# Triangle update: layer-norm sums over the channels moved from TensorE to VectorE, and twelve instead of eight gate tiles made ahead

### What is the reference?

```python
def _ln(x, g, b):
    m = jnp.mean(x, axis=-1, keepdims=True)
    v = jnp.var(x, axis=-1, keepdims=True)
    return (x - m) / jnp.sqrt(v + EPS) * g + b
a = jax.nn.sigmoid((x @ Wa1 + ba1) * (x @ Wa2 + ba2))
b = jax.nn.sigmoid((x @ Wb1 + bb1) * (x @ Wb2 + bb2))
g = jax.nn.sigmoid(x @ Wg + bg)
z = jnp.einsum('bikc,bkjc->bijc', a, b)          # 16 channels c
return g * (_ln(z, ln2_g, ln2_b) @ Wz + bz)
```

### What does the change do?

The 16 products of `zmean` and the 16 of `zvar` go. VectorE sums the four channels of each `z` bank with a reduction out of PSUM and adds the four sums; it then centres each bank with one instruction that multiplies the sum by -1/16 and adds `z`. The squares are summed by two reductions over 1024 elements in SBUF and one addition, and the square root is asked for by a signal. TensorE starts each bank of `z` as soon as ScalarE has copied that bank's part of `af`, and no longer waits for all four. `LEAD` goes from 8 to 12: the second of the three groups of gate tiles is made in `bank_v`, which ScalarE empties for it; the groups left for the stretch of the last products go from six to five. ScalarE interleaves the first gates with the squares.

```diff
-LEAD = 8
+LEAD = 12
...
@@ units of the banks @@
-("ab", 16), ("zmean", 1), ("z", 4), ("zvar", 3), ("gate", TILES - LEAD)])
+("ab", 16), ("z", 4), ("lead", 4), ("gate", TILES - LEAD)])
...
@@ -930,14 +930,9 @@
                         c = 4 * u + j
                         last = tr(A(n)[:, N * j:N * j + N], abt[:, c, :], ident)
                     last.then_inc(act_full.sem, 1)
-                n = VU("zmean")
-                pe.wait_ge(act_done.sem, act_done.emptied(b, AU("af", 3)))
-                pe.wait_ge(vec_done.sem, vec_done.free(b, n))
-                for c in range(C):
-                    last = mm(V(n)[:, 0:N], af[:, N * c:N * c + N], bf[:, N * c:N * c + N], start=c == 0, stop=c == C - 1)
-                last.then_inc(vec_full.sem, 1)
                 for u in range(4):
                     n = VU("z", u)
+                    pe.wait_ge(act_done.sem, act_done.emptied(b, AU("af", u)))
                     pe.wait_ge(vec_done.sem, vec_done.free(b, n))
                     for j in range(4):
                         c = 4 * u + j
@@ -948,8 +943,7 @@
                 def gates(banks, units, done, full, n):
 
 
-                    for j in range(4):
-                        pe.wait_ge(done.sem, done.free(b, units + j))
+                    pe.wait_ge(done.sem, done.free(b, units + 3))
                     for j in range(4):
                         row = slice(32 * j, 32 * j + 1)
                         mm(banks(units + j)[:, :], ones[row, :], bc(bgs[row, :], 1, 4), start=True, stop=False,
@@ -963,15 +957,8 @@
 
                 pe.wait_ge(bias_ready.sem, bias_ready.at(b, 1))
                 gates(A, AU("lead", 0), act_done, act_full, 0)
-                n = VU("zvar")
-                pe.wait_ge(vec_done.sem, vec_done.free(b, n + 2))
-                for c in range(C):
-                    if c % 4 == 0:
-                        pe.wait_ge(zsq_ready.sem, zsq_ready.at(b, c // 4 + 1))
-                    last = mm(V(n)[:, 0:N], ident, z2[:, N * c:N * c + N], start=c == 0, stop=c == C - 1)
-                last.then_inc(vec_full.sem, 3)
-                for n in range(1, LEAD // 4):
-                    gates(A, AU("lead", 4 * n), act_done, act_full, n)
+                gates(V, VU("lead", 0), vec_done, vec_full, 1)
+                gates(A, AU("lead", 4), act_done, act_full, 2)
                 for u in range(4):
                     n = AU("znt", u)
                     pe.wait_ge(zn_ready.sem, zn_ready.at(b, u + 1))
@@ -1204,19 +1191,39 @@
                 for u in range(4):
                     act.wait_ge(act_full.sem, act_full.full(b, AU("af", u)))
                     nc.scalar.activation(af[:, TILE * u:TILE * u + TILE], A(AU("af", u))[:, :], ACT.Copy).then_inc(act_done.sem, 1)
-                for u in range(4):
+
+                def z_squares(u):
                     at = slice(TILE * u, TILE * u + TILE)
                     act.wait_ge(vec_done.sem, vec_done.emptied(b, VU("z", u)))
                     nc.scalar.activation(z2[:, at], za[:, at], ACT.Square).then_inc(zsq_ready.sem, 1)
-                for g in range(LEAD):
-                    if g == 4:
-                        n = VU("zvar")
-                        act.wait_ge(vec_full.sem, vec_full.full(b, n + 2))
-                        nc.scalar.activation(root[:, :], V(n)[:, 0:N], ACT.Sqrt, bias=sm[:, 63:64], scale=1.0 / C)\
-                            .then_inc(root_got.sem, 1)
-                    act.wait_ge(act_full.sem, act_full.full(b, AU("lead", g)))
-                    nc.scalar.activation(tile_rows(big1, g), A(AU("lead", g))[:, :].rearrange("p (e n) -> p e n", e=2), ACT.Sigmoid)\
-                        .then_inc(act_done.sem, 1)
+
+                def lead(g):
+
+                    if g // 4 == 1:
+                        n = VU("lead", g % 4)
+                        act.wait_ge(vec_full.sem, vec_full.full(b, n))
+                        nc.scalar.activation(tile_rows(big1, g), V(n)[:, :].rearrange("p (e n) -> p e n", e=2),
+                                             ACT.Sigmoid).then_inc(vec_done.sem, 1)
+                    else:
+                        n = AU("lead", g if g < 4 else g - 4)
+                        act.wait_ge(act_full.sem, act_full.full(b, n))
+                        nc.scalar.activation(tile_rows(big1, g), A(n)[:, :].rearrange("p (e n) -> p e n", e=2),
+                                             ACT.Sigmoid).then_inc(act_done.sem, 1)
+
+                lead(0)
+                z_squares(0)
+                z_squares(1)
+                lead(1)
+                z_squares(2)
+                z_squares(3)
+                lead(2)
+                lead(3)
+                roots[0] += 1
+                act.wait_ge(root_ask.sem, root_ask.at(b, roots[0]))
+                nc.scalar.activation(root[:, :], root[:, :], ACT.Sqrt, bias=sm[:, 63:64], scale=1.0 / C)\
+                    .then_inc(root_got.sem, 1)
+                for g in range(4, LEAD):
+                    lead(g)
                 for u in range(4):
 
                     act.wait_ge(act_full.sem, act_full.full(b, AU("znt", u)))
@@ -1730,18 +1737,22 @@
                         dve.wait_ge(vec_full.sem, vec_full.full(b, n))
                         dst = abt[:, :, 16 * (k - 2):16 * (k - 2) + 16].rearrange("p n (j l) -> p l j n", l=4)
                         v.tensor_copy(dst, V(n)[:, :].rearrange("p (l j n) -> p l j n", l=4, j=4)).then_inc(vec_done.sem, 1)
-                n = VU("zmean")
-                dve.wait_ge(vec_full.sem, vec_full.full(b, n))
-                link_done(ts(tq[:, :], V(n)[:, 0:N], 1.0 / C, None, ALU.mult), n)
+
                 for u in range(4):
                     n = VU("z", u)
                     dve.wait_ge(vec_full.sem, vec_full.full(b, n))
-                    tt(z[:, 4 * u:4 * u + 4, :], V(n)[:, :].rearrange("p (c j) -> p c j", j=N), bc(tq[:, :], 1, 4), ALU.subtract)\
-                        .then_inc(vec_done.sem, 1)
-                roots[0] += 1
-                dve.wait_ge(root_got.sem, root_got.at(b, roots[0]))
-                v.reciprocal(tu[:, :], root[:, :]).then_inc(vec_done.sem, 3)
-                dve.wait_ge(vec_done.sem, vec_done.emptied(b, VU("zvar", 2)))
+                    link(red((tu if u else tq)[:, :], V(n)[:, :].rearrange("p (c j) -> p j c", j=N), AX.X, ALU.add))
+                    if u:
+                        link(tt(tq[:, :], tq[:, :], tu[:, :], ALU.add))
+                for u in range(4):
+                    stt(z[:, 4 * u:4 * u + 4, :], bc(tq[:, :], 1, 4), -1.0 / C,
+                        V(VU("z", u))[:, :].rearrange("p (c j) -> p c j", j=N), ALU.mult, ALU.add).then_inc(vec_done.sem, 1)
+                for u in range(2):
+                    dve.wait_ge(zsq_ready.sem, zsq_ready.at(b, 2 * u + 2))
+                    link(red((sbc if u else tu)[:, :], z2[:, 1024 * u:1024 * u + 1024].rearrange("p (c j) -> p j c", j=N),
+                             AX.X, ALU.add))
+                tt(root[:, :], tu[:, :], sbc[:, :], ALU.add).then_inc(root_ask.sem, 1)
+                inverse_root(tu[:, :], N)
                 for u in range(4):
                     at = slice(32 * u, 32 * u + 32)
                     tt(z2.rearrange("p (j c) -> p c j", c=C)[:, :, at], z[:, :, at], bc(tu[:, at], 1, C), ALU.mult)\
```

More of the change, by code:

```diff
@@ L136 @@
             ("inv1", 8), ("p1", 32), ("zh", 4), ("inv2", 8), ("p2", 16),
-            ("x2t", 32), ("abx", 8), ("af", 4), ("lead", LEAD), ("znt", 4), ("zz", 32)])
+            ("x2t", 32), ("abx", 8), ("af", 4), ("lead", 8), ("znt", 4), ("zz", 32)])
 VU = Units([("s2", 1), ("s2w", 1), ("s1t", 1), ("group", 2), ("s2t", 1), ("rows_gn", 1), ("xft", 4), ("sbc", 1), ("gram", 1), ("rh", 4), ("sc", 2), ("wh", 8), ("u", 2), ("bsum", 1), ("fy", 4), ("inv0", 16), ("mean", 1), ("y", 16),
             ("rows", 2), ("turned", 4), ("o0", 2), ("var0", 1), ("inv1", 16), ("zh", 4), ("hc", 2), ("hm", 4), ("o1", 2), ("var1", 1),
-            ("inv2", 16), ("p2", 16), ("gn2", 1), ("bias", 2), ("ab", 16), ("zmean", 1), ("z", 4), ("zvar", 3), ("gate", TILES - LEAD)])
+            ("inv2", 16), ("p2", 16), ("gn2", 1), ("bias", 2), ("ab", 16), ("z", 4), ("lead", 4), ("gate", TILES - LEAD)])
 CHUNKS = (4, 5, 6, 7, 0, 1, 2, 3)
@@ L232, in bc @@
     return v.to_broadcast(shape)
-DVE_STEPS = 58
+DVE_STEPS = 68
 def build(nc, x, const, places, cols, vec, proj, kernels_dram, out):
@@ L329, in build @@
         dve_step, table_ready, dc_set, squared_y = sig("dve_step", DVE_STEPS), sig("table_ready", 1), sig("dc_set", 1), sig("squared_y", TILES)
-        root_ask, root_got = sig("root_ask", 6), sig("root_got", 9)
+        root_ask, root_got = sig("root_ask", 7), sig("root_got", 9)
         x_in = [sig(f"x_in{j}", 16) for j in range(8)]
```

### Where does the old version spend its time?

One profiled execution on the slowest core, in us unless ns is written; L12 is line 12 of the kernel. 1 busy time (PEld: TensorE's weight loads), 2 busy tenths in 40 slices (PEclk: granted clock), 3 DMA queues, 4 the chain that ended last, 5 costly groups with the idle time before them and its releaser, 6 DMA issues.

```text
span 899.9 us, 19310 instructions
## 1 busy us (share of the span) xinstructions
PE 769.2 (85%) x7348; PEld 537.6 (60%) x7348; DVE 539.0 (60%) x1004; ACT 453.3 (50%) x890; POOL 77.3 (9%) x64
## 2 busy tenths in 40 slices
PE   5979999788978956899889999997798896778994
PEld 4748785455754643388667688653566464535883
DVE  5975436676757797625610624558476659954464
ACT  4843526525642776444368343462456147943541
POOL 0000000000100000004620000000011000000166
PEclk9989999899999988999989999997999899989997
DMA  8757000004960000014468900000099100000044
GB/s 240 231 232 315 1 1 2 1 1 78 182 119 0 15 1 1 1 48 141 188 226 301 376 1 2 2 1 0 4 172 181 23 1 3 1 1 1 1 181 193
DMA packets 41584, 78.09 MB, mean 87 GB/s; under 512 B 1425, under 2 KB 34449, under 8 KB 35089
## 3 DMA queue, kind: packets, MB, share of 16 engines
q1 hardware_dynamic: 39184, 60.03, 18.6%
q0 software_dynamic: 2304, 16.78, 10.2%
HBM read 56.61 MB, written 20.19 MB: 85 GB/s over the span
## 4 chain that ended last, share of the span: by engine, by line
PE 54%; issue 24%; DVE 15%; POOL 3%; ACT 2%; DMA 1%; POOLq 0%; DVEq 0%; SPq 0%; ACTq 0%
PE bank_v L763 4%; PE bank_v L788 4%; PE bank_v L681 3%; PE bank_v L510 3%; PE bank_a L478 3%; PE bank_a L533 3%; POOL big L1247 3%; PE bank_v L960 3%; PE bank_a L510 2%; PE bank_v L439 2%; PE bank_a L494 2%; PE bank_v L455 2%; DVE big L1689 2%; DVE bn L1579 2%; PE bank_a L663 2%
## 5 line engine op out<-in xcount | busy, mean ns | idle before, releaser
L1247 POOL TENSOR_TENSOR big<-big 128x512 f32<-128x512 f32 x44 | 63.1, 1460 | 338.6 <-DVE big L1755 338.6
L881 PE MATMUL bank_a<-cst,big 128*128 128x128 f32 x256 | 43.3, 309 | 27.1 <-DVE big L1689 25.7
L1755 DVE TENSOR_TENSOR big<-bank_a,big 128x512 f32<-128x512 f32 x64 | 40.9, 682 | 36.3 <-PE bank_a L992 36.2
L1149 ACT ACTIVATE big<-bank_a,gs 128x512 f32<-128x512 f32 x64 | 38.8, 689 | 35.1 <-PE bank_a L494 35.1
L881 PEld LDWEIGHTS bank_a<-cst,big 128*128 128x128 f32 x256 | 32.0, 157 | 39.8 <-issue 21.6
L1652 DVE COPY h1w<-bank_v 128x512 f32<-128x512 f32 x64 | 41.3, 686 | 24.1 <-PE bank_v L788 23.8
L1240 POOL DMA_DIRECT2D big<-x x16 | 14.0, 875 | 479.4 <-DVE big L1658 479.4
L1124 ACT ACTIVATE za<-big 128x512 f32<-128x512 f32 x64 | 40.2, 629 | 27.1 <-DVE big L1563 13.0
L1228 ACT ACTIVATE big<-bank_v 128x512 f32<-128x512 f32 x48 | 28.7, 597 | 41.5 <-PE bank_v L960 41.5
L960 PEld LDWEIGHTS bank_v<-wgs,big 128*128 128x128 f32 x384 | 43.8, 192 | 9.1 <-issue 9.1
L960 PE MATMUL bank_v<-wgs,big 128*128 128x128 f32 x384 | 46.1, 278 | 0.0
(11 more groups left out here) (395 smaller groups left out, 1734.8 us busy)
## 6 DMA issues: line engine op xcount, KB each, us to landing
big<-x SPq DMA_DIRECT2D x16, 1024.0 KB, 16.5
big<-x POOLq DMA_DIRECT2D x16, 1024.0 KB, 8.2
out<-big SPq DMA_DIRECT2D x16, 1024.0 KB, 3.9
za<-x SPq DMA_DIRECT2D x16, 512.0 KB, 4.1
zb<-x SPq DMA_DIRECT2D x16, 512.0 KB, 4.5
head_tables<-big SPq DMA_DIRECT2D x1, 3328.0 KB, 29.2
big<-head_tables SPq DMA_DIRECT2D x1, 3328.0 KB, 13.0
col<-cols SPq DMA_DIRECT2D x1, 933.0 KB, 4.9
```

The costliest lines, as they stand in the source:

```text
L881: last = tr(A(n)[:, N * j:N * j + N], big2[:, at:at + N], ident)
L1247: tt(dst, dst, tile_rows(big1, g), ALU.add).then_inc(out_pool.sem, 1)
L1755: tt(tile_rows(big1, k), A(n)[:, :].rearrange("p (e n) -> p e n", e=2), tile_rows(big1, k), ALU.mult)\
```

### How fast was the old version?

| | before |
|---|---|
| median of three runs | 909.44 us (906.97 to 913.13) |
| the profiled execution's own time | 901.65 us |
| its span | 899.9 us |
| TensorE matmul busy | 769.2 us (85%) |
| VectorE busy | 539.0 us (60%) |
| ScalarE busy | 453.3 us (50%) |
| GpSimd busy | 77.3 us (9%) |
| mean granted TensorE clock | 0.944 of full speed |
| chain that ended last | PE 54%, issue 24%, DVE 15%, POOL 3% |

### Did it help?

Change in run time: -0.81%.

| | before | after |
|---|---|---|
| median | 906.97 us (901.86 to 913.13, 13 runs) | 898.24 us (891.2 to 904.21, 13 runs) |
| the profiled execution's own span | 899.9 us | 889.5 us |
| ratio of the runs, 95% interval | | 0.9919 (0.9893 to 0.9946) |

The ratio is worth 906.97 x 0.0081 = 7.3 us; the two medians lie 8.7 us apart. Behind this table, a difference between two kernels is taken from their ratios to the kernel before, unless it says that it comes from a trace.

What follows compares the result with a forecast made beforehand. TensorE was taken to bound z to the last products; 2.6 us there and 1.4 us behind gave 4.0 us per batch element, 8.0 us in all. Allowing for slower reductions, 7 us was taken: 902.5 us, range 897.5 to 908.0.

Steps and rivals of the forecast that it cites:

- the two sums: Between z and the last products: removing TensorE's sums over channels saves 7.5 us for each batch element.
- The net of 2.6 us up to the last products: Last products start 2.6 us earlier: sums and earlier z start save 7.5 and 0.5, gates and waits cost 4.6 and 0.8.
- The 0.8 us of waits for banks: Ahead of the last products: TensorE's waits for banks take about 0.8 us off the saving.
- VectorE was quick enough: Condition before centring: at 0.7 us a bank, centring ends near 393.8 us, as before, allowing 4.0 us for each element.
- The moved group of gates: One more group of gates ahead of the last products costs 4.6 us and brings 1.4 us behind.
- 1.4 us for each element behind: Stretch behind the last products' start: one group fewer carries gates, 4.3 us instead of 5.7 us, bringing 1.4 us.
- The pace of a group without gates: Behind the last products' start: VectorE and its banks set 4.3 us for a group of four tiles.
- the quick case: Whole kernel: VectorE's reductions are quick enough, saving 4.0 us for each batch element, 8.0 us in all.
- a slower one of 5.6 us: Whole kernel: reductions at 1.05 us a bank make TensorE wait for bank_v, leaving 2.8 us for each batch element.
- The way to a slower kernel that the forecast named: Reductions well over 1.4 us a bank stall TensorE and lower its clock, ending near 915 us; slower by over 1%: 0.06.

### Why was the prediction right?

The forecast was 902.5 us from 909.44 us, 7 us less; the median is 898.24 us, and the ratio of 0.9919 (0.9893 to 0.9946) says 7.3 us less (8.7 us by the medians). The main steps held, one term was too large, one was too cautious, and the closeness of 7 to 7.3 is in part luck, as the end of this section tells.

**The main cause: products taken off an engine that had no gap.** The forecast said that TensorE bounds the stretch from z to the last products, so that the two sums, 7.5 us for each batch element, count in full. They do. With 32 products that nothing reads put back into the changed kernel, and VectorE's sums kept, the last products (those of normalized `z` with `Wz`) came 7.12 and 7.14 us later in the two elements and the kernel took 913.2 us, a ratio of 1.0073 to the kernel before, against 0.9919. That is 14.0 us for 2 x 7.1 us of products; the forecast's 7.5 us came from the lengths of two rows that overlap their neighbours a little.

**The net of 2.6 us up to the last products.** From the start of the transposes ahead of `z`, which are the same in both kernels, the last products come 24.81 and 24.80 us later, against 27.83 and 28.10 us before: 3.02 and 3.30 us less. In the first element the end of `z` comes 4.30 us earlier after the transposes' start (3.6 for the product of the mean, 0.7 from the earlier start), the sum of squares is 3.6 us less, and the added group of gates is 4.84 us more: 4.30 + 3.57 - 4.84 = 3.03. The 0.8 us of waits for banks that the forecast took off did not come: VectorE left `bank_v` 0.7 us before TensorE asked for it.

**VectorE was quick enough, but barely.** The forecast had 0.7 to 1.05 us for a reduction of a bank and twice that for 1024 elements. Out of PSUM it is 0.69 us, out of SBUF 1.94 us, so one fell at the low end and the other near the high one. The second was no open question: the kernel before makes a sum over 8 values 512 bytes apart in another stage, and its trace has the duration.

```profile
L1535 DVE TENSOR_REDUCE at<-big x2: 1933/1935/1937, 114.1 to 553.3; 128x128 f32<-128x1024 f32 x2
```

The reciprocal still came 4.4 us earlier than before (15.97 against 20.40 us after the transposes). That earlier root is no gain by itself, but the full gain needs it. With the two reductions of the squares done twice, 3.9 us more on VectorE, the reciprocal came 19.76 us after the transposes, TensorE waited 2.07 us for a bank and then worked at a lower granted clock, and the kernel took 908.03 us, ratio 1.0005: all of the gain was gone. About 1.8 us of the 3.9 us found room.

**The moved group of gates costs more than it brings.** The forecast charged 4.6 us for it ahead (measured: 4.84 us) and credited 1.4 us behind. With eight tiles ahead instead of twelve and everything else as changed, the kernel took 894.87 us, ratio 0.9875, 4.0 us less than with twelve by the point estimates, though the intervals overlap a little. With twelve tiles in the old kernel it took 915.77 us, ratio 1.0084, 7.6 us more. So the two parts of the change pull against each other: the sums on VectorE with eight tiles ahead are worth 906.97 x 0.0125 = 11.3 us, and the twelve tiles give about 4 us of it back. The traces of the two, at granted clocks of 0.941 and 0.942, show only 1.4 us of these 4 in the changed stretches (3.1 us without one group of gates that ran 1.6 us longer at a lower clock with eight tiles); the median runs had 0.938 with eight tiles and 0.931 with twelve, and how much of the rest is the clock stays open. (The kernel with eight tiles keeps the changed one's second group in `bank_v`, its order of the squares and its earlier start of `z`, so these are part of the 11.3 us; none of the three was run alone.) In the changed kernel the group costs less than in the old one, because without it TensorE waits 1.24 us for the first normalized part of `z` and a little for the others.

**The term that was mis-sized: 1.4 us for each element behind.** It measured 1.19 us in the first element and 0.56 us in the second. The pace of a group without gates was forecast at 4.3 us and is 4.23 and 4.58 us in the first element. With three such groups TensorE idles 3.2 us ahead of each of the last two, and the last one then runs at half clock in both elements: its 16 products take 2.09 us. Before, the second element's last group still ran at full clock, in 1.15 us. The timelines of the second element, TensorE alone, the kernel before and then the changed one:

```profile
889.29 1.15 PE L992 MATMUL bank_a<-wzs,zb 32*128 32x256 f32 x16 [3.23 <-DVE big L1755]
```

```profile
873.60 1.26 PE L979 MATMUL bank_a<-wzs,zb 32*128 32x256 f32 x16 [3.16 <-DVE big L1766]
878.07 2.09 PE L979 MATMUL bank_a<-wzs,zb 32*128 32x256 f32 x16 [3.21 <-DVE big L1766]
```

The 0.94 us between 2.09 and 1.15 is about what is missing in that element. The Trainium skill, "TensorE: Matmul & The Clock Gate", section "Loop structure matters more than you think", shows a loop with a long wait for a DMA before every product as one whose products run cold. Here the waits are for VectorE and come before groups of products: the last row of the changed kernel agrees, and the row of the kernel before, at full clock behind a wait of 3.23 us, does not.

**Where luck came in.** The two errors, waits that did not come and a tail worth less, nearly cancel: 4.2 and 3.9 us for the two elements, where 4.0 us were worked out for each. The traces thus have the 8 us of the quick case in the changed stretches, and another 2.3 us in code that is the same in both. The runs say 7.3 us. The 7 us was a middle between the quick case and a slower one of 5.6 us that did not occur, and it had no term for TensorE's clock, which was lower in the median run of the changed kernel (0.931, against 0.938 before) than in its profiled one (0.942). What that cost was not measured alone. The way to a slower kernel that the forecast named, reductions of well over 1.4 us a bank, did not occur.

### What carries over to other kernels?

Work is worth its full duration only when it leaves an engine that has no gap, and then only until the next engine's chain ends last: measure how much room the receiving engine has before giving it more (here 3.9 us more of VectorE time took the whole gain away, in its trace less by the 2.1 us that TensorE waited in each element than by the lower clock behind it). Filler work placed ahead of a serial chain pays only as far as the engine would have waited; here the third group cost 4.8 us of TensorE and filled about 2.3 us of waits (the last products came 24.8 us after the transposes with it and 22.3 us without). When two ideas come in one change, run each alone: one of these gave about 11 us and the other took about 4 back, by the ratios. Before you estimate the duration of an instruction, look for the same shape elsewhere in the trace of before. And look at the granted clock of the profiled run beside that of the median run, since the trace may be of a quicker execution.

### What did the runs show of the hardware?

- The strided reductions here read PSUM at the plain rate and SBUF slower. Four values 512 bytes apart out of PSUM: 0.69 us for 512 elements, the same as a plain product out of PSUM (0.68 us) and as a reduction over 512 adjacent elements of SBUF (0.69 us). Eight values 512 bytes apart out of SBUF: 1.94 us for 1024 elements, where an addition of two operands of 1024 adjacent elements of SBUF takes 1.22 us. The two strided sums also differ in how many values they add, 4 and 8, and no run separates that. The Trainium skill, "Advanced Engine Details and Errata", section "Memory Cachelines", says that accesses which each fall in another 16-byte line of SBUF are slower. The SBUF rows agree in direction. For PSUM it tells of 8-byte lines and of a loss for matmuls; VectorE shows no such loss here. The rows of the changed kernel (ns minimum/median/maximum):

```profile
L1744 DVE TENSOR_REDUCE tu<-bank_v x6: 691/691/692, 388.0 to 823.7; 128x128 f32<-128x512 f32 x6
```

```profile
L1752 DVE TENSOR_REDUCE tu<-zb x2: 1942/1944/1946, 393.8 to 827.1; 128x128 f32<-128x1024 f32 x2
```

```profile
L1525 DVE TENSOR_REDUCE sm<-big x4: 687/687/689, 96.9 to 533.9; 128x4 f32<-128x512 f32 x4
```

```profile
L1636 DVE TENSOR_TENSOR za<-za x4: 1224/1226/1226, 187.5 to 712.2; 128x1024 f32<-128x1024 f32 x4
```

- TensorE's granted clock can be lower behind waits of 1 to 3 us, and not at the same place in each element. With eight tiles ahead, the same code ran at 0.70 of full clock in the first 5.71 us of the last products of the first element and at 1.00 in the second; the first element took 67.82 us and the second 65.64 us. The waits just ahead were the same within 0.02 us (1.24 us, then three of 0.23 to 0.25 us, then 0.87 us), so they alone do not decide it. The DMA engines were busy in the first window (0.66) and idle in the second, but that does not decide it either: the same window of the changed kernel's first element ran at 1.00 with a DMA share of 0.68. What does is open. The windows of that kernel (the clock is the third number from the end):

```profile
403.62:409.33 5.71, 5.71 (x43) 4.95 (x44) 3.81 (x5) 0.67 (x2) 3.80 (x3) 0.70 0.66 184
...
841.01:846.72 5.71, 5.71 (x58) 4.83 (x58) 3.83 (x5) 1.79 (x3) 3.80 (x3) 1.00 0.00 0
```

A difference of 2 us in one profiled stretch can thus be the clock's, and a change of 1% has to be read from stretches and from the ratio of many runs together.
